# Two cross-attention stages of a decoder: key stacks loaded by pairs of heads, late context chunks loaded in place, one reciprocal a batch, maxima in PSUM

### What does this kernel compute?

```python
q = split_heads(query @ Wq + bq)
k = split_heads(bank @ Wk + bk)
v = split_heads(bank @ Wv + bv)
scores = jnp.einsum('bhqd,bhkd->bhqk', q, k) / scale
attn = jax.nn.softmax(scores, axis=-1)
out = jnp.einsum('bhqk,bhkd->bhqd', attn, v)
out = out.transpose(0, 2, 1, 3).reshape(B, -1, D)
return out @ Wo + bo
...
x = _layernorm(x + _L0_attn_ref(x, ...), axis=-1)
x = _layernorm(x + _L0_xattn_ref(x, ctx_1024, ...), axis=-1)
x = _layernorm(x + _L0_ffn_ref(x, ...), axis=-1)
x = _layernorm(x + _L1_attn_ref(x, ...), axis=-1)
x = _layernorm(x + _L1_xattn_ref(x, ctx_1024, mask_BxS2_ik0, ...), axis=-1)
x = _layernorm(x + _L1_ffn_ref(x, ...), axis=-1)
```

### What does the change do?

The stack of keys is loaded by pairs of heads into four half-buffers with a semaphore each, where it was loaded by four heads into two. Context chunks 2 and 3 of later batches are loaded into the place of their own low part. The sums are copied by ScalarE to one tile, which one reciprocal inverts. The maxima are written to PSUM. The residual of a batch is added within the next batch, and the queries are projected and stored by token halves. In layer 0 the next part's weights are split within the last batch.

```diff
+        top[0] = cT_at + 4 * C * KEYS
+        ctx_late = at("ctx_late", [P, C, KEYS], fp32)
+        top[0] = vv_at
...
-        top[0] = raw_at + 4 * BLK
-        rinv, lows = at("rinv", [P, C, T], fp32), at("lows", [P, C, T], fp32)
...
+        p_at = top[0]
+        rinv, lows = at("rinv", [P, C, T], fp32), at("lows", [P, C, T], fp32)
+        top[0] = p_at
...
+        nraw = psS[0][0:T, KEYS + 2 * T:KEYS + 2 * T + 2]
...
+        def context_part(b, c):
+
+            if c < 2:
+                return ctx_raw[:, c, :]
+            return ctx_more[:, c - 2, :] if isinstance(b, int) and b == 0 else ctx_late[:, c, :]
...
-            def context(L, b, cs):
-                for c in cs:
-                    wait_apart(sp, (A.ctx_even, A.ctx_odd)[c % 2], 2 * (NB * L + b) + c // 2)
-                    sp.dma_start(ctx_raw[:, c % 2, :], d["ctxT"][c, :, bass.ds(b * KEYS, KEYS)])\
-                      .then_inc((A.ctx_in0, A.ctx_in1)[c % 2], 16)
+            def context(L, b):
+                for c in range(2):
+                    wait_apart(sp, (A.ctx_even, A.ctx_odd)[c], 2 * (NB * L + b))
+                    sp.dma_start(ctx_raw[:, c, :], d["ctxT"][c, :, bass.ds(b * KEYS, KEYS)])\
+                      .then_inc((A.ctx_in0, A.ctx_in1)[c], 16)
+
+            def context_rest(L, b):
+
+                wait_apart(sp, A.k_mm, 2 * C * (NB * L + b))
+                for c in range(2, C):
+                    sp.dma_start(ctx_late[:, c, :], d["ctxT"][c, :, bass.ds(b * KEYS, KEYS)])\
+                      .then_inc(A.more_in, 16)
...
-            def keys_in(L, b, g):
-
-                B = b + NB * L
+            def keys_in(L, b, t):
+
+                B, g, j = b + NB * L, t // 2, 2 * (t % 2)
                 wait_apart(sp, A.kd_out0, 16 * C * B + 16 * (g + 1))
                 wait_apart(sp, A.kd_out1, 16 * C * B + 16 * (g + 1))
-                wait_apart(sp, A.st_mm, H * B + G * (g - 1))
+                wait_apart(sp, A.st_mm, H * B + 2 * t - 6)
+                ks_in = (A.ks_in0, A.ks_in1, A.ks_in2, A.ks_in3)[t % 4]
                 for r, x in enumerate((0, 1, 0)):
-                    sp.dma_start(kS[HD * r:HD * (r + 1), g % 2, :, :].bitcast(fp32),
-                                 k_dram[g % 2, :, x, :].rearrange("(j p) n -> p j n", j=G))\
-                      .then_inc((A.ks_in0, A.ks_in1)[g % 2], 16)
+                    sp.dma_start(kS[HD * r:HD * (r + 1), g % 2, j:j + 2, :].bitcast(fp32),
+                                 k_dram[g % 2, HD * j:HD * (j + 2), x, :].rearrange("(j p) n -> p j n", j=2))\
+                      .then_inc(ks_in, 16)
                 if L == 1:
-                    sp.dma_start(kS[STACK:STACK + 1, g % 2, :, :].bitcast(fp32),
-                                 mask_dram[bass.ds(b, 1), :].unsqueeze(1).to_broadcast([1, G, KEYS]))\
-                      .then_inc((A.ks_in0, A.ks_in1)[g % 2], 16)
-
-            def queries_out(L):
-                for u in range(2 * C):
-                    m, h = u // 2, u % 2
+                    sp.dma_start(kS[STACK:STACK + 1, g % 2, j:j + 2, :].bitcast(fp32),
+                                 mask_dram[bass.ds(b, 1), :].unsqueeze(1).to_broadcast([1, 2, KEYS]))\
+                      .then_inc(ks_in, 16)
+
+            def queries_out(L, us):
+                for u in us:
+                    h, m = divmod(u, C)
                     sp.wait_ge(A.q_lo, 2 * C * L + u + 1)
                     sp.dma_start(q_dram[:, :, m, h * HALF:(h + 1) * HALF].rearrange("x p t -> p x t"),
-                                 qst[:, u % 2, :, :].bitcast(fp32)).then_inc((A.q_out0, A.q_out1)[h], 16)
+                                 qst[:, u % 2, :, :].bitcast(fp32)).then_inc((A.q_out0, A.q_out1)[u % 2], 16)
...
-                        context(L, b + 1, (0, 1))
+                        context(L, b + 1)
                     keys_out(L, b, 2, 1)
-                    keys_in(L, b, 2)
+                    keys_in(L, b, 4)
+                    keys_out(L, b, 3, 0)
+                    keys_in(L, b, 5)
                     if not last:
                         queries_in(L, b + 1, 0)
-                    keys_out(L, b, 3, 0)
                     keys_out(L, b, 3, 1)
                     if not last:
-                        context(L, b + 1, (2, 3))
-                    keys_in(L, b, 3)
+                        context_rest(L, b + 1)
+                    keys_in(L, b, 6)
+                    keys_in(L, b, 7)
                     if not last:
                         queries_in(L, b + 1, 1)
                         queries_in(L, b + 1, 2)
                         keys_out(L, b + 1, 0, 0)
                         keys_out(L, b + 1, 0, 1)
                         keys_in(L, b + 1, 0)
+                        keys_in(L, b + 1, 1)
                         keys_out(L, b + 1, 1, 0)
                         queries_in(L, b + 1, 3)
                         keys_out(L, b + 1, 1, 1)
-                        keys_in(L, b + 1, 1)
+                        keys_in(L, b + 1, 2)
+                        keys_in(L, b + 1, 3)
                         keys_out(L, b + 1, 2, 0)
 
                 def first():
                     keys_in(L, 0, 0)
+                    keys_in(L, 0, 1)
                     keys_out(L, 0, 1, 0)
                     keys_out(L, 0, 1, 1)
-                    keys_in(L, 0, 1)
-                    queries_out(L)
+                    queries_out(L, range(C))
+                    sp.wait_ge(A.q_out0, 16 * C * L + 32)
+                    sp.wait_ge(A.q_out1, 16 * C * L + 32)
+                    for g in range(C):
+                        queries_in(L, 0, g)
+                    queries_out(L, range(C, 2 * C))
+                    keys_in(L, 0, 2)
+                    keys_in(L, 0, 3)
                     sp.wait_ge(A.q_out0, 16 * C * (L + 1))
                     sp.wait_ge(A.q_out1, 16 * C * (L + 1))
-                    for g in range(C):
-                        queries_in(L, 0, g)
                     keys_out(L, 0, 2, 0)
...
-                        if t == 0 and not first:
+                        if t == 1 and not first:
                             root(base + b - 1, 0)
-                        if t == 1:
+                        if t == 2:
                             add_bias(L, b, None, base + b, A.resid_done)
                         if t in CONTEXT_AT and not last:
                             context_lo(L, b + 1, CONTEXT_AT[t][0])
+                        if L == 0 and last and t >= 3:
+                            split_ffn0(t - 3)
+                    if L == 0 and last:
+                        pool.wait_ge(w_split, BLOCKS["u2"] + 2)
                     low_values(L, b)
...
-                    for n, i in FFN0_BLOCKS:
-                        split_lo(n, i, FFN0_W[n])
+                    split_ffn0(5)
...
-                src = ctx_raw
-                if not isinstance(b, int) or b:
-                    act.wait_ge((A.ctx_in0, A.ctx_in1)[c % 2], 16 * (2 * b + c // 2 + (2 * NB - 1) * L))
-                elif c < 2:
-                    act.wait_ge((A.ctx_in0, A.ctx_in1)[c], 16 + 16 * (2 * NB - 1) * L)
-                else:
-                    act.wait_ge(A.more_in, 32 + 32 * L)
-                    src = ctx_more
+                B = b + NB * L
+                act.wait_ge((A.ctx_in0, A.ctx_in1, A.more_in, A.more_in)[c], (16, 16, 32, 32)[c] * (B + 1))
                 if c == 0:
-                    wait(act, A.k_mm, 2 * C * (b + NB * L))
-                nc.scalar.activation(cT.hi[:, c, :], src[:, c % 2, :], ACT.Copy).then_inc(A.ctx_hi, 1)
+                    wait(act, A.k_mm, 2 * C * B)
+                nc.scalar.activation(cT.hi[:, c, :], context_part(b, c), ACT.Copy).then_inc(A.ctx_hi, 1)
...
-                def high_values(b):
+                def sums_and_high_values(b):
 
                     B = b + NB * L
                     act.wait_ge(A.u_done, PAIRS * B + PAIRS)
                     wait(act, A.o_lo, B)
+                    for j in range(G):
+                        r = 2 * HD * (1 - j % 2)
+                        cp = nc.scalar.activation(rinv[HD * j:HD * (j + 1), :, :], heads_sum[r:r + HD, j:H:G, :], ACT.Copy)
+                    cp.then_inc(A.sums, 1)
                     for j in range(G):
                         r = HD * (j % 2)
                         cp = nc.scalar.activation(oraw[HD * j:HD * (j + 1), :, :], heads_sum[r:r + HD, j:H:G, :], ACT.Copy)
...
+                        if L == 0 and last and t >= 2:
+                            if t == 2:
+                                act.wait_ge(A.v_mm, NKC * NB)
+                                act.wait_ge(A.k_mm, 2 * C * NB)
+                            n, i = FFN0_BLOCKS[t - 2]
+                            weights_hi(n, i, FFN0_W[n])
                     if not last:
                         values_hi(L, b + 1, 0)
                         values_hi(L, b + 1, 1)
                         keys_hi(L, b + 1, 1, 1)
-                    high_values(b)
```

(64 more changed lines are left out.)

### What does the profiler show before the change?

One profiled execution on the slowest core, in us unless ns is written; L12 is line 12 of the kernel. 1 busy time (PEld: TensorE's weight loads), 2 busy tenths in 40 slices (PEclk: granted clock), 3 DMA queues, 4 the chain that ended last, 5 costly groups with the idle time before them and its releaser, 6 DMA issues.

```text
span 2747.9 us, 36078 instructions
## 1 busy us (share of the span) xinstructions
PE 2259.8 (82%) x12528; PEld 2052.7 (75%) x12528; DVE 1233.8 (45%) x1674; ACT 910.9 (33%) x1539; POOL 942.4 (34%) x670
## 2 busy tenths in 40 slices
PE   4687887778875679778788787876899999999997
PEld 3676677667665568567676666766899999999997
DVE  7355655566555538625665556655551000200022
ACT  2244333433344134324333443334222222311131
POOL 4343323432334453324332343334222222222222
PEclk9788887889867787788888888987999999999998
DMA  4343434444322110144343444432121111111111
GB/s 139 101 120 95 116 96 110 106 112 107 95 64 80 28 40 0 37 137 113 99 112 100 117 108 111 109 93 65 54 61 54 61 61 61 54 61 61 57 54 44
DMA packets 123349, 226.31 MB, mean 82 GB/s; under 512 B 36824, under 2 KB 73944, under 8 KB 123160
## 3 DMA queue, kind: packets, MB, share of 16 engines
q1 hardware_dynamic: 123288, 225.51, 29.8%
HBM read 169.93 MB, written 55.53 MB: 82 GB/s over the span
## 4 chain that ended last, share of the span: by engine, by line
PE 61%; DVE 18%; DMA 8%; issue 4%; POOL 4%; ACT 3%; SPq 2%; DVEq 0%; POOLq 0%; ACTq 0%
PE psS L299 11%; PE psS L301 11%; PE psS L300 11%; DVE rinv L1105 6%; PE psO L1540 5%; PE psS L1502 3%; DVE nraw L1082 3%; DMA kS<-mask_bias 3%; PE psJ L299 3%; PE psJ L300 3%; PE psJ L301 3%; DMA kS<-k_parts 2%; DVE nmx L1089 2%; PE psS L1526 2%; PE psT L299 1%
## 5 line engine op out<-in xcount | busy, mean ns | idle before, releaser
L487 POOL TENSOR_TENSOR pT<-p,pT 128x600 fp32r<-128x600 f32 x256 | 374.6, 1470 | 763.6 <-ACT pT L742 763.2
L656 POOL TENSOR_TENSOR fw_lo<-raw,fw_hi 128x1024 fp32r<-128x1024 f32 x88 | 217.1, 2467 | 571.2 <-ACT fw_hi L899 571.2
L299 PE MATMUL psS<-hid_hi,fw_hi 128*128 128x400 f32 x1152 | 397.5, 345 | 15.4 <-DVE hid_lo L1431 10.6
L301 PE MATMUL psS<-hid_hi,fw_lo 128*128 128x400 f32 x1152 | 400.0, 347 | 0.0
L300 PE MATMUL psS<-hid_lo,fw_hi 128*128 128x400 f32 x1152 | 399.3, 347 | 0.0
L1082 DVE TENSOR_REDUCE nraw<-psS 100x1 f32<-100x722 f32 x256 | 231.8, 905 | 186.7 <-PE psS L1502 178.3
L1502 PE MATMUL psS<-kS,qS 97*100 97x512 f32 (+1 forms) x512 | 167.1, 401 | 149.6 <-DMA kS<-mask_bias 50.6
L1431 DVE TENSOR_TENSOR hid_lo<-h_act,hid_hi 128x800 fp32r<-128x800 f32 x32 | 32.2, 1079 | 555.3 <-ACT hid_hi L991 555.3
L1540 PE MATMUL psO<-pT,vv 128*96 128x200 f32 (+1 forms) x1536 | 228.1, 292 | 35.1 <-DVE heads_sum L1096 33.6
L299 PEld LDWEIGHTS psS<-hid_hi,fw_hi 128*128 128x128 f32 x1152 | 217.8, 189 | 16.3 <-issue 11.2
L1540 PEld LDWEIGHTS psO<-pT,vv 128*96 128x96 f32 (+1 forms) x1536 | 190.6, 190 | 43.2 <-issue 38.1
(11 more groups left out here) (309 smaller groups left out, 4715.2 us busy)
## 6 DMA issues: line engine op xcount, KB each, us to landing
kS<-k_parts SPq DMA_DIRECT2D x192, 361.0 KB
raw<-ffn_dram SPq DMA_DIRECT2D x88, 512.0 KB, 3.5
k_parts<-kst SPq DMA_DIRECT2D x64, 362.0 KB, 3.4
k_parts<-kst SPq DMA_DIRECT2D x64, 360.0 KB, 2.7
ctx_raw<-ctxT_dram SPq DMA_DIRECT2D x60, 361.0 KB, 3.6
qS<-q_parts SPq DMA_DIRECT2D x192, 50.0 KB, 5.0
q_parts<-qst SPq DMA_DIRECT2D x16, 400.0 KB, 2.5
raw<-wk_dram SPq DMA_DIRECT2D x4, 512.0 KB, 3.7
```

The lines of the kernel that those rows point to most:

```text
L299: nc.tensor.matmul(out, st[0], mv_[0], start=first, stop=False)
L301: return nc.tensor.matmul(out, st[1], mv_[0], start=False, stop=last)
L487: nc.gpsimd.tensor_tensor(pT[:, h % 4, :, T:2 * T], p[:, h % 2, :].rearrange("p (k t) -> p k t", k=NKC), pT[:, h % 4, :, 0:T], ALU.subtrac ...
L656: nc.gpsimd.tensor_tensor(fw.lo[:, e, :], raw[:, e, :], fw.hi[:, e, :], ALU.subtract)\
```

### How fast was the old version?

| what | value |
|---|---|
| median of the runs | 2744.96 us |
| profiled execution, own time | 2749.89 us |
| profiled execution, span | 2747.9 us |
| TensorE matmul busy, granted clock | 2259.8 us (82%), 0.866 |
| VectorE, ScalarE, GpSimd busy | 1233.8, 910.9, 942.4 us |
| DMA moved | 226.31 MB, mean 82 GB/s |
| four reciprocals a batch, line 1105 | 64 x 2.64 us = 169.2 us |
| GpSimd weight split 128x1024, line 656 | 2.47 us each |
| TensorE waiting for VectorE's nmx, line 1510 | 97.1 us |

### What happened to the run time?

Faster: a run takes 6.7% less time than it did.

The kernel after takes 2565.76 us, the median of 4 runs (2561.58 to 2567.09), beside 2746.41 us before: a ratio of 0.9335, 95% interval 0.9314 to 0.9355, or 180.7 us less. The profiled execution spans 2563.9 us.

What follows compares the result with a forecast made beforehand. In cross-attention, about 1,400 us, TensorE sets the pace, held once a batch by late key stacks and once by VectorE. 2745 - 80 - 45 - 60 - 20 + 20 = 2560 us, between 2490 and 2650.

Steps and rivals of the forecast that it cites:

- The load waits: Cross-attention stages: TensorE's waits for key stacks, 92 us in all, mostly go with loads by pairs; 80 us back.
- a load queue behind a context chunk: Key loads, refilling four heads at once, stand in the queue behind a context chunk that waits for its single buffer.
- The reciprocals: Turn of the batch: one reciprocal of about 2.65 us for four of 10.61 us closes TensorE's 3.49 us wait; 45 us.
- the slack foreseen: Turn of the batch: ScalarE's four added copies of the sums were expected to find slack.
- The clock: TensorE behind the two long waits: slow key matmuls lose about 2.5 us each, 14 times, 70 us; counted as 60.
- The next layer's weights and the queries in halves: Six weight blocks split inside the last batch (2.47 us each on GpSimd) and queries in halves: 20 us together.
- Waits move and PSUM maxima cost a little: Against the gain: waits move, maxima are read from PSUM, nmx waits of 49.9 us shrink only in part; 20 us off.
- The slow side: Twice as many loads in one queue land later, 2 us more per batch: about 2780 us; chance of slower 0.03.

### Why the prediction came out as it did

The main cause of the 180.7 us is the turn of the batch on VectorE: with the four reciprocals alone put back the kernel took 2646.1 us where it takes 2565.8, so one reciprocal for four is worth 80 us. Next come the loads: with keys by four heads and context chunks through two buffers, both put back, it took 2615.8 us, 50 us more.

The forecast of 2560 us was 6 us from the time, but its terms were off on both sides, so that nearness is in part luck.

- *The load waits give 80 us, with their clock 110 (80 and half of the 60).* That the waits would go was right: 99.3 us of them, none left. Put back, they cost 50 us and not 110, because the kernels differ in one thing more. VectorE's normalisation, which GpSimd holds up in the changed kernel (below), is not held with the loads put back. There 124.3 us of waits for keys come back, and TensorE is busy 19.0 us longer, but 88.7 us of waits for heads_sum, VectorE's reduction of a pair's output, are gone. The reason given, a load queue behind a context chunk, was half of it. Loading keys by pairs alone (2563.8 us with the context as before) and placing the chunks alone (2553.6 us with the keys as before) each removed nearly all of the wait (19.3 and 24.0 us left); undoing either alone cost nothing.
- *The reciprocals give 45 us, with their clock 75.* Measured 80 us: the mechanism was right, and the sum too, with two errors that offset. The waits gave 62.5 us (50.2 for nmx, the negated maxima, and 12.3 at the last batch of each layer), TensorE's busy time 20.7 us. ScalarE's copies had the slack foreseen; VectorE waited 0.79 us for them at the turn read.
- *The clock gives 60 us.* TensorE's busy time fell by 42.6 us for the same matmuls, so this term was too large; the new waits of 6.35 us are again followed by slow matmuls (1.28 us for six, at a granted clock of 1.2 GHz, which take 0.77 us at 2.4 GHz).
- *The next layer's weights and the queries in halves give 20 us.* At the end of layer 0's attention, the kernel before:

```profile
818.26 0.75 PE L299 MATMUL psO<-wqo_hi,oT_hi 128*100 128x512 f32 x1 [14.31 <-DVE oT_lo L1158]
...
849.73 2.90 PE L1475 MATMUL psS<-ident,x_res 100*128 100x100 f32 x16 [24.46 <-DVE xT_lo L1041]
```

and the kernel after:

```profile
700.90 0.50 PE L1537 MATMUL psS<-kS,qS 97*100 97x210 f32 x1 [10.08 <-ACT qS L774]
...
736.69 0.75 PE L309 MATMUL psO<-wqo_hi,oT_hi 128*100 128x512 f32 x1 [8.38 <-DVE oT_lo L1196]
...
751.84 2.90 PE L1509 MATMUL psS<-ident,x_res 100*128 100x100 f32 x16 [8.17 <-DVE xT_lo L1074]
```

  The wait ahead of the feed-forward part fell by 16.3 us, and a new wait of 10.1 us for ScalarE, which splits those weights within the batch, takes most of it back: 6.2 us are left. The fall for oT_lo, the heads' output behind the reciprocals, is 5.9 us and belongs to the reciprocals (14.3 us again with four of them). The first scores start at 111.2 us, not 117.0 us, and the same wait for queries in layer 1 fell from 10.3 to 5.6 us. That is 16.7 us together, an estimate from these rows; neither part was run by itself.
- *Waits move and PSUM maxima cost a little: 20 us.* This was the step that failed. The maxima in PSUM are a gain for the cast: all 128 take 0.16 us, where from SBUF they took up to 2.29 us beside GpSimd. The forecast counted the waits for nmx of layer 1 alone, 49.9 us, and let them shrink in part; in both layers they were 97.1 us and fell to 5.1. And the wait that moved was 86.5 us, not 20: the normalisation, moved from pair 2 to pair 3 of the next batch's pairs of heads, met GpSimd's unbroken work, took 6.64 us for 0.54 and held heads_sum. Moved back to pair 2 by itself, the kernel took 2532.1 us, 33.7 us less than the change as it was made. With the maxima in SBUF and the rest as changed it took 2569.8 us: the cast is held in place of the normalisation, and nothing is gained or lost.

The slow side, twice as many loads landing later, did not show: the key waits are gone from the list.

The parts undone singly come to 50 + 80 + 4 - 34 us, and 17 us more are read at the edges: some 117 of the 180.7 us. The other 63 are not assigned. They need not close, since the gain of a normalisation no longer held lies in three of these differences (loads, maxima, normalisation); how much of each it is was not measured. A part may be the residual, which VectorE no longer adds ahead of the next batch's maxima (TensorE's waits for the maxima of the scores fell from 24.5 to 14.0 us); that was not tried.

On the hold itself: the normalisation, reading and writing SBUF, ends 0.27 us after GpSimd's run in the changed kernel; the cast from SBUF ends 0.02 us after it before the change and again with the maxima put back in SBUF; the split of a context chunk ends 0.77 us after it with the normalisation at pair 2. The casts that read PSUM are never held. The same normalisation at the same pair took 0.54 to 0.84 us in the kernels with keys by four heads, where GpSimd has gaps there. By the Trainium skill, "SBUF — State Buffer", section "Who interferes with whom", VectorE and GpSimd share a pair of SBUF ports that one of them holds for a whole instruction while the other blocks, and copies, casts and tensor_scalar can need it in their fast mode, as tensor_tensor with two SBUF inputs does against GpSimd's reads. The trace agrees (0.54 to 6.67 us for the normalisation, 0.90 to 4.98 us for the split with two SBUF inputs), and shows more: the hold lasted over several GpSimd instructions in a row, not over one. That the ports are the cause is read from what ran side by side; no run took GpSimd's work away. Why the keys by pairs bring GpSimd's instructions together is open too.

### What carries over to other kernels?

Look for an operation of VectorE whose longest time is many times its shortest, and lay GpSimd's timeline beside it: here 0.5 us operations became 2 to 6 us in whichever place first met GpSimd's unbroken work, so shielding one (operands in PSUM) or moving one only pays if the next in line is clear too. A reciprocal of 128 partitions took as long as one of 32 (2.65 and 2.64 us, 400 elements each), so gather four narrow ones into one of full height if another engine can do the gathering. Before crediting a change that has two remedies for one wait, undo each alone and then both: here undoing each alone cost nothing, and both 50 us. And look whether a wait elsewhere went when the old one came back: here 88.7 us did, so that the 50 us are a net sum.

### What was not expected of the hardware?

- VectorE's 100x512 normalisation took 6.64 us in place of 0.54 us and was let through only when GpSimd, five instructions later, had nothing to do. Those five follow one another without a gap in the trace, and the change of one for the next did not let it in.
- A cast of 100x2 elements took up to 2.29 us from SBUF (0.169 us at the least) and never over 0.164 us from PSUM, 128 times each. Both write to SBUF.
- With long waits of TensorE gone the mean granted clock was 0.890 where it had been 0.866, and with the normalisation at pair 2 it was 0.899. This gave back 42.6 us of TensorE's busy time in the first case and 53.8 us in the second (2206.0 for 2259.8).
